# Rotation, conditioned attention and feed-forward: first phase reordered, context turns a unit later, output projection in pieces

**Profile.** How to read it: one execution, slowest core, us unless ns; L and a number is a source line. 1 busy time by engine, 2 the same in 40 slices (tenths; PEclk the granted TensorE clock), 3 DMA queues, 4 the chain that set the end, 5 groups by cost and what they waited for, 6 DMA issues and landing times.

```text
span 470.1 us, 9801 instructions
## 1 busy us (share of the span) xinstructions
PE 429.0 (91%) x3262; PEld 318.7 (68%) x3262; DVE 347.1 (74%) x961; ACT 354.1 (75%) x608; POOL 279.0 (59%) x233
## 2 busy tenths in 40 slices
PE   1694989998989999899999999899998989999996
PEld 1371657776767677576767767677776777888885
DVE  6668868877869888796988889699987465454442
ACT  5476978889978688998868899889999390808070
POOL 0292394879999267999916799899682622020000
PEclk9997899999999999999999999999999999999999
DMA  7996797899998589999867999997943000000101
GB/s 230 357 338 181 257 344 270 266 297 293 367 289 239 199 246 302 288 381 309 257 192 240 305 295 374 306 310 223 346 137 103 0 1 29 16 25 22 41 4 46
DMA packets 71302, 102.56 MB, mean 218 GB/s; under 512 B 4566, under 2 KB 37846, under 8 KB 71254
## 3 DMA queue, kind: packets, MB, share of 16 engines
q1 hardware_dynamic: 71250, 101.96, 68.1%
q10 hardware_dynamic: 4, 0.00, 0.0%
HBM read 87.26 MB, written 14.68 MB: 217 GB/s over the span
## 4 chain that ended last, share of the span: by engine, by line
PE 63%; DVE 12%; ACT 10%; issue 6%; POOL 6%; DMA 1%; DVEq 0%; ACTq 0%; SPq 0%; POOLq 0%
PE bank_t L944 14%; PE bank_c L955 10%; PE bank_s L929 8%; PE bank_t L1049 6%; PE bank_m L863 3%; POOL ring L543 3%; ACT scores L723 3%; PE bank_m L984 3%; PE bank_c L1065 3%; PE bank_m L1065 2%; DVE scores L1263 2%; PE bank_m L873 2%; PE bank_s L934 2%; ACT probs L732 2%; PE bank_s L1049 2%
## 5 line engine op out<-in xcount | busy, mean ns | idle before, releaser
L1263 DVE CUSTOM_DVE_ANT_0 scores<-bank_s,ring 128x512 f32<-128x512 f32 x256 | 169.9, 685 | 44.6 <-PE bank_s L929 26.5
L723 ACT ACTIVATE scores<-scores,row_low 128x512 f32<-128x512 f32 x256 | 176.8, 720 | 24.2 <-DVE row_low L1263 22.7
L543 POOL TENSOR_TENSOR ring<-ring,mask_add 128x1024 f32<-128x1024 f32 x90 | 193.5, 2150 | 0.0
L944 PE MATMUL bank_t<-cst,scores 128*128 128x128 f32 x1024 | 154.6, 274 | 3.4 <-ACT probs L732 2.9
L944 PEld LDWEIGHTS bank_t<-cst,scores 128*128 128x128 f32 x1024 | 127.6, 141 | 35.6 <-ACT scores L723 7.4
L929 PE MATMUL bank_s<-stack_k,stack_q 96*128 96x512 bf16 x256 | 99.7, 390 | 9.4 <-DMA stack_k<-term_rows 4.7
L732 ACT ACTIVATE probs<-bank_t 128x512 f32<-128x512 f32 x160 | 94.0, 588 | 6.8 <-PE bank_t L944 6.0
L1273 DVE COPY probs<-bank_t 128x512 f32<-128x512 f32 x96 | 65.8, 686 | 0.5 <-PE bank_t L944 0.5
L955 PE MATMUL bank_c<-probs,V 128*32 128x256 f32 x1024 | 61.9, 382 | 1.5 <-issue 1.5
L929 PEld LDWEIGHTS bank_s<-stack_k,stack_q 96*128 96x128 bf16 x256 | 25.1, 98 | 32.1 <-DVE row_low L1263 17.0
L955 PEld LDWEIGHTS bank_c<-probs,V 128*32 128x32 f32 x1024 | 30.2, 109 | 23.2 <-issue 6.5
(11 more groups left out here) (151 smaller groups left out, 575.2 us busy)
## 6 DMA issues: line engine op xcount, KB each, us to landing
ring<-in_fside_Bx16xSxS SPq DMA_DIRECT2D x128, 512.0 KB, 6.4
stack_q<-term_rows SPq DMA_DIRECT2D x16, 384.0 KB, 4.3
stack_k<-term_rows SPq DMA_DIRECT2D x16, 384.0 KB, 5.5
term_rows<-parts SPq DMA_DIRECT2D x14, 384.0 KB, 5.1
term_rows<-parts SPq DMA_DIRECT2D x14, 256.0 KB, 4.9
term_rows<-parts SPq DMA_DIRECT2D x18, 128.0 KB, 4.4
probs<-in_x SPq DMA_DIRECT2D x4, 512.0 KB, 9.6
w_raw<-in_L_cond_W SPq DMA_DIRECT2D x2, 1024.0 KB, 7.0
```

What stands on the lines that cost most here:

```text
L543: pool.tensor_tensor(src, src, mask_add[:, bass.ds(b * NT + q, 2), :], ALU.add).then_inc(masked, 1)
L723: act.activation(scores[:, u % NSC, :], scores[:, u % NSC, :], ACT.Exp, scale=-1.0, bias=row_low[:, u % NSC:u % NSC + 1]).then_inc(exped, 1)
L944: mm = pe.transpose(t_bank(b, u)[:, P * k:P * k + P], scores[:, u % NSC, P * k:P * k + P], ident)
L1263: dve.tensor_tensor_reduce(out=scores[:, u % NSC, :], in0=s_bank(b, u)[:, :], in1=ring[:, slot_of(b, c), u % 4 // 2, u % 2, :], scale=-1.0 ...
```

**Old kernel.**

| what | us |
|---|---|
| median of 3 runs | 471.65 |
| profiled execution | 471.95 |
| its span in the profile | 470.1 |
| TensorE busy, over the span | 429.0 (91%) |
| ScalarE busy, over the span | 354.1 (75%) |
| DVE busy, over the span | 347.1 (74%) |
| GpSimd busy, over the span | 279.0 (59%) |
| TensorE busy, 84 to 360 us | 91.43 + 86.38 + 87.96 = 265.8 of 276 |
| ScalarE busy, 50 to 60 us | 10.00 of 10 |

**Computes.**

```python
x = rotate(x, theta, phi)                       # pairs (x0,x1) by theta, (x2,x3) by phi, one angle a sequence
scale, shift = split(silu(sin_emb(timestep)) @ W_ada + b_ada)
x = ln(x) * (1 + scale) + shift
q, k, v = x @ Wq + bq, x @ Wk + bk, x @ Wv + bv          # 16 heads of 16
scores = q @ k.T / sqrt(16) + attention_bias
probs = softmax(where(src_mask, -inf, scores))
x = x + ((probs @ v) @ Wo + bo)
h = ln(x) * g2 + beta2
return x + gelu2(h @ W1 + b1) @ W2 + b2                  # 256 -> 1024 -> 256
```

**Change tried.** Sequence 1 is rotated and its statistics taken earlier: its cosines on ScalarE ahead of batch 0's rounding, its sines on DVE ahead of the first rest of the projections, its statistics behind that rest. ScalarE's four normalisations of batch 1 leave units 3 to 6 and stand ahead of the first unit; DVE's `low_means` leaves unit 1 likewise. DVE's split of the query and key weights moves behind batch 0's normalisation. The first two bias loads are issued behind the sequences and the masks; the stores of the first queries and keys wait for their own side only, and the first stacked load is made in two, of one head and of three. The context turn, the denominator and the division come a unit later in each block. Each half of the output projection (eight products) is made in two pieces of four, in two units that follow each other. Some work for later batches changes its unit (`HAT2_AT`, `SCALE2_AT`, `SHIFT2_AT`, `ROW_AT`).

```diff
-STATS_ORDER = [0, 2, 3, 1]
-COS_ORDER = [0, 2, 3, 1]
...
-PV_AT, COPY_AT, CTX_TURN_AT, DENOM_AT, DIVIDE_AT = 4, 6, 7, 10, 10
+PV_AT, COPY_AT, CTX_TURN_AT, DENOM_AT, DIVIDE_AT = 4, 6, 8, 11, 11
...
-HAT_AT, SCALE_AT, SHIFT_AT = [3, 4, 5, 6], 2, 3
-HAT2_AT, SCALE2_AT, SHIFT2_AT, ROW_AT = [44, 45, 46, 47], 13, 14, 16
+SCALE_AT, SHIFT_AT = 2, 3
+HAT2_AT, SCALE2_AT, SHIFT2_AT, ROW_AT = [32, 33, 36, 37], 11, 12, 8
...
 def stack(eng, b, g, first=False):
...
+            if first and g == 0:
+                for dst, m in ((stack_q, 0), (stack_k, 2)):
+                    eng.dma_start(dst[:, 0, 0:1, :], term_rows[m, 0:16].rearrange("(h d) s n -> (d s) h n", h=1)).then_inc(stacked_soon, 16)
+                for dst, m in ((stack_q, 0), (stack_k, 2)):
+                    eng.dma_start(dst[:, 0, 1:4, :], term_rows[m, 16:64].rearrange("(h d) s n -> (d s) h n", h=3)).then_inc(stacked[0], 16)
+                return
...
 def store_half(eng, side, half, done):
-            eng.wait_ge(rest2, 2)
-            eng.wait_ge(cast2, 2)
+            eng.wait_ge(rest2, side + 1)
+            eng.wait_ge(cast2, side + 1)
...
-            for c in range(2):
-                load_bias(0, c, first=True)
             for b in range(1, B):
                 sp.dma_start(x_raw[:, NT * b:NT * b + NT, :], x[b]...)
             load_mask(1, B, 1)
-            for c in range(2, RING):
+            for c in range(RING):
                 load_bias(0, c, first=True)
...
 # ScalarE
+            cosines(1)
             for c in range(NC):
                 round_first(c, pair[c])
...
-            for b in COS_ORDER[1:]:
+            for b in range(2, B):
                 cosines(b)
...
             deviations(NT, TILES)
+            for i in range(NT, 2 * NT):
+                hat(i)
...
-                    if first and u in HAT_AT:
-                        hat(NT + HAT_AT.index(u))
...
 # TensorE
-                if u % 16 == 0:
+                if isinstance(b, int) and b == 0 and u == 0:
+                    pe.wait_ge(stacked_soon, MOVES * 16)
+                elif u % 16 == 0 or (isinstance(b, int) and b == 0 and u == 2):
                     pe.wait_ge(stacked[g % 2], (b * 2 + g // 2 + 1) * (MOVES * 16))
...
-            def project_out(b, i):
+            def project_out(b, i, tiles=(0, 1)):
                 pe.wait_ge(back_out, b * 2 + i + 1)
-                for q in range(2):
+                for q in tiles:
...
-                mm.then_inc(wo_done, 1)
+                if tiles[-1] == 1:
+                    mm.then_inc(wo_done, 1)
...
-                        if u == at + 2 and not first:
-                            project_out(b - 1, i)
+                        if u in (at + 2, at + 3) and not first:
+                            project_out(b - 1, i, (u - at - 2,))
...
             turn(B - 1, UNITS - 1)
+            ctx_turn(B - 1, HALVES - 2)
             back_turn(B - 1, 0)
...
 # DVE: the split of w_qk moves from ahead of row_scales(0) to behind the norms of batch 0
             dve.tensor_tensor(w_v_parts[:, 1, :, :], w_v[:, :, :], w_v_parts[:, 0, :, :], ALU.subtract).then_inc(w_split, 1)
+            sines(1)
             first_rest(0, SIDES[0], bank_e[0])
+            statistics(1)
...
-            for b in STATS_ORDER[1:]:
-                if b == 1:
-                    sines(1)
+            for b in range(2, B):
                 statistics(b)
...
+            low_means()
...
-                    if first and u == 1:
-                        low_means()
```

More of the change, by code:

```diff
@@ L238, in rotate_then_attend_then_feed_forward @@
         stored = [sem(f"stored{i}") for i in range(2)]
+        stacked_soon = sem("stacked_soon")
         stacked = [sem(f"stacked{i}") for i in range(2)]
@@ L570, in rotate @@
             def rotate(b):
-                pool.wait_ge(cos_part, 2 * COS_ORDER.index(b) + 2)
+                pool.wait_ge(cos_part, 2 * b + 2)
                 pool.wait_ge(sin_part, 4 * (b - 1))
@@ L719, in _, with hat @@
             deviations(NT, TILES)
+            def hat(i):
+                if i == NT:
+                    act.wait_ge(shift_col, 1)
+                act.activation(X[:, i, :], X[:, i, :], ACT.Identity, scale=rstd[:, i:i + 1], bias=low_mean[:, i:i + 1]).then_inc(hatted, 1)
+            for i in range(NT, 2 * NT):
+                hat(i)
             def exp(b, u):
@@ L744, in copy_back @@
                                bank_m[:, :].rearrange("p (c n) -> p c n", c=NC), ACT.Copy).then_inc(back_out, 1)
[L746 to L750, removed]
             def batch(b, first, last):
@@ L1133, in sine @@
                 if i % 2 == 0:
-                    dve.wait_ge(cos_part, 2 * COS_ORDER.index(b) + i // 2 + 1)
+                    dve.wait_ge(cos_part, 2 * b + i // 2 + 1)
                 src, dst = (v[:, NT * b:NT * b + NT, :].rearrange("p t (n e) -> p (t n) e", e=4) for v in (x_raw, X))
@@ L1150, in statistics @@
                 for i in range(NT * b, NT * b + NT):
-                    dve.wait_ge(stat_done, NT * STATS_ORDER.index(b) + i - NT * b + 1)
+                    dve.wait_ge(stat_done, i + 1)
                     dve.bn_aggr(meanvar[:, i, :], stats[:, i, :]).then_inc(aggr_done, 1)
@@ L1209, in v_bias @@
                     .then_inc(v_out, 1)
[L1211 to L1216, removed]
             row_scales(0)
@@ L1223, in _ @@
                 norm(t)
+            dve.wait_ge(proj_in, 16 * 6)
+            for i in range(2):
+                dve.wait_ge(w_rounded, i + 1)
+                dve.scalar_tensor_tensor(out=w_qk_parts[:, 1, :, D * i:D * i + D], in0=w_qk[:, :, D * i:D * i + D],
+                                         scalar=1.0 if i else DH ** -0.5, in1=w_qk_parts[:, 0, :, D * i:D * i + D],
+                                         op0=ALU.mult, op1=ALU.subtract).then_inc(w_split, 1)
             dve.wait_ge(wscaled, 1)
```

**Outcome.** The edit saved 3.5% of the run time.

The kernel takes 455.25 us (455.11 to 455.67, 4 runs) against 471.96 us before, timed beside it (471.42 to 472.71): a ratio of 0.9646, with a 95% interval of 0.9630 to 0.9663. That is 16.7 us faster, against 6 that were forecast. The profiled execution took 455.11 us, its span is 453.3 us.

What follows compares the result with a forecast made beforehand. DVE was taken to end the chain of waits at the start, and TensorE, busy 265.8 of 276 us, to bound the steady stretch. 471.65 - 4 (start) - 2 (steady stretch) = 465.7 us, range 462 to 470.

Steps and rivals of the forecast that it cites:

- the turn: Steady stretch: most of TensorE's 5.7 us waiting for ScalarE's context copy should go, part returning; 2 us counted with projection pieces.
- the start: Start of attention: first maximum at about 42 us, first exponential 1.5 us earlier, ScalarE relief and earlier masks; 4 us in sum.
- The steady stretch: TensorE, busy 265.8 of 276 us, can lose only its waits; 2 us counted, with the output projection in two pieces.
- The relief of ScalarE: Units after the first exponential: a ScalarE busy without a gap is relieved of 2.0 us by moving four normalisations ahead.
- The masks' part: GpSimd's passes over batch 1 start some 10 us earlier, so masks holding DVE near 64 us come in time: about 0.5 us.
- The strongest way to the other side: Later division directly ahead of the product needing the bank: some 30 products wait 0.3 us, 9 us back, about 474.5 us; slower 0.07.
- The tail: End of the kernel: it should not change.

**Why the prediction was wrong: the turn too small, the moved work left out, the start too large.**

Forecast were 465.7 us (462 to 470), measured 455.25. The main cause of the 16.7 us is the context turn, made a unit later: with the turn, the denominator and the division alone put back, the kernel takes 464.07 us, 8.8 us more than the 455.25 us of the changed one. Which of the three counts was not separated. The work for later batches that changed its unit comes next (459.50 us with all of it put back, 4.2 us), then the first phase (456.76 us, 1.5 us) and the output projection in pieces (456.22 us, 1.0 us). These four make 15.5 of the 16.7 us. The two smallest are no larger than the width of their 95% intervals (1.7 and 2.3 us), so the rest is not assigned; nor was any part tried alone in the kernel before.

**The steady stretch was given 2 us of TensorE's waits: this step failed.** The prediction reasoned that TensorE, busy 265.8 of 276 us, can lose only its waits, and counted 2 us of them for turn and projection. From unit 32 of batch 0 to the last unit the same 2,339 products took 14.0 us less: 9.2 us out of 10.1 us of idle time, which the prediction had in view, and 4.8 us out of time that the profile called busy, where it saw nothing to gain. A score product lasts 0.38 us in the records, but its follower starts 0.22 us after it in an unbroken stream; so up to 0.16 us of each break is covered by the record and counted busy. The records' own lengths did not change (those of the turns sum to 134.5 us before and after); without breaks they overlap more. The Trainium skill says in "Perfetto Trace Analysis", section "Identifying the Most-Contended Engine", that the busy share of matmuls is no good measure of how close a kernel is to its limit, and names the busy share of the weight loads as a better one. The trace agrees that the first misleads: it said 96% before and 99.6% after, and the stretch still lost 14.0 us. The share of the weight loads, 193.37 of 273.8 us (71%) before and 192.88 of 259.8 us (74%) after, left room, but does not say how much of it can be had. The section's reason, that pipelined instructions look smaller in the trace, is not what these records show: they are longer than the spacing of the products.

**The turn was sized by its own waits, 5.7 us, less a part: too small.** With the turn put back alone, 3.6 us of its waits came back and 8.8 us of time (7.4 us of span in the profiled run). TensorE takes its list in order, so while the turn waits 0.74 us for ScalarE's copy, the score product behind it, which needs nothing from ScalarE, waits too, and DVE then starts its maximum late. DVE stood idle for 6.7 us ahead of five such maxima, one behind each listed wait of the turn, against 1.5 us at the same units of the changed kernel. These five places cost 4.5 us in the start times of the maxima. So the listed wait is the first loss of a chain, not the sum. The other 3.5 us of the 8.0 us that this kernel lost behind unit 8 stand at units where the profile lists no wait of the turn, block ends among them; what makes them was not separated.

**The moved work for later batches was given nothing: left out.** Four normalisations on ScalarE at units 44 to 47 stood among the casts of the next batch, and cost 1.1 us in each of the two batches that have them (2.1 us when put back alone). The addition of the output bias on GpSimd (4.7 us for two batches) stood ahead of the masks of the next batch's first units, and DVE sat idle 2.68 us in the trace of before, until just behind the end of the first of these masks, at 130.90 us:

```profile
123.93 4.73 POOL L561 TENSOR_TENSOR X<-X,bo_row 128x1024 f32<-128x1024 f32 x2
128.59 0.22 POOL L540 TENSOR_TENSOR pool_spare<-eps 128x1 f32<-128x1 f32 x1
128.73 2.17 POOL L543 TENSOR_TENSOR ring<-ring,mask_add 128x1024 f32<-128x1024 f32 x1
```

```profile
131.03 0.69 DVE L1263 CUSTOM_DVE_ANT_0 scores<-bank_s,ring 128x512 f32<-128x512 f32 x1 [2.68 <-issue]
```

Put back alone the addition cost 1.0 us. Both could be read from the profile of before, in the stretch in which the prediction looked only at TensorE's waits.

**The start: 4 us forecast, 1.5 when put back alone.** The forecast was a first exponential 1.5 us earlier, 2.0 us of relief for ScalarE, whose four normalisations stood among the first exponentials, and 0.5 us by masks that come in time. The first maximum came at 42.20 us (forecast: about 42) and the first exponential at 45.63 us (45.2). But this lead did not last. With the whole first phase put back alone, the first maximum came 1.95 us later than in the changed kernel and the maximum of unit 8 0.71 us earlier. In between, TensorE worked at half its clock, with 0.43 us from one score product to the mask product behind it instead of 0.22, until about 48 us in that kernel and about 50 us in the changed one. Six kernels with the changed first phase differ by up to 1.2 us at unit 8, so how much of the lead is lost is not settled by single executions. The relief of ScalarE did come: from unit 8 to unit 16 the old first phase lost 1.9 us against the changed one, where TensorE waited up to 0.72 us at a time for ScalarE's copies, and from there on the distance stays 1.1 to 1.2 us. The masks' part is not seen. The prediction read from the chain of waits that they hold DVE near 64 us, but in the trace of before DVE works without a gap from 63.02 to 68 us; GpSimd's pass over batch 1 did start at 44.46 us instead of 54.71, with no time of its own behind it.

**The strongest way to the other side did not come.** The later division was to make some 30 products wait 0.3 us each, for about 474.5 us (474.7 by its own terms); in the trace after, TensorE has no listed wait for the division, and its listed waits come to 0.9 us from 84 to 345 us.

**The tail does not change: right.** From the last unit's maximum to the end of the span it takes 111.7 us before and 111.9 us after.

**What to carry to other kernels.**

In an engine that takes its list in order, a wait of one small instruction is paid by all that stands behind it: put each instruction at least as far behind its producer as that producer's engine can be late, and size the move by the whole chain, not by the wait that the profile lists. A unit-by-unit table of start times, one against the other, shows at which unit two kernels draw apart; a batch that lacks some work, as the third one lacks the four normalisations, shows whether the loss goes with that work. And the few instructions that an engine with much idle time does for a later stage matter by where in its list they stand: 4.7 us on GpSimd, ahead of the masks, left DVE idle for 2.7 us there, though moving it alone was worth only 1.0 us.

**What the runs showed of the hardware.**

The records' busy time of TensorE is not work alone: the same products came to 263.7 us with breaks in the stream and to 258.9 us without.

TensorE's granted clock fell to its lower level (1.2 of 2.4 GHz) around the pauses ahead of the first units: at about 40 us before, in a pause of 4.74 us, and at about 43 us after, behind pauses of 1.36, 1.07 and 1.44 us. Its mean from 40 to 50 us was 0.50 before and 0.66 after. It rose again at about 50 us in both, although the first score product came at 41.9 us before and at 38.8 us after.

In six kernels with the same first phase the time of unit 8 varied by 1.2 us: the two furthest ahead (0.7 us) had the higher clock back at about 49.2 us, the one furthest behind (0.5 us) at about 52.0 us. After that they kept their distance to about 0.05 us wherever nothing differed.
